# New orders of four engines' loops, and new PSUM banks, in a six-layer windowed transformer

## The diff under test

The PSUM banks of the layers are handed out anew, and the waits that guard a bank or a buffer follow from that and from the new orders. In the loops of TensorE, ScalarE, VectorE and GpSimd the same steps stand in another order. A turn now projects tile n-1, works on the attention of tile n-1 and n-2, and on the FFN of tile n-3. Half 0 of the heads runs ahead: its transposes and scores stand in the turn that projects the tile, and its values and output projection one turn later; the values and output projection of half 1 come another turn later. On ScalarE, the squares of the queries' half 0 stand at the end of the turn before. The instructions, their shapes and their number stay.

```diff
@@ -214,16 +214,16 @@
-        pq = (bank(2), bank(1))
-        pk = (bank(6), bank(4))
-        trq = (bank(3), bank(6))
-        trk = (bank(5), bank(0))
-        sc = (bank(7), bank(0))
-        prt = (bank(5), bank(3))
-        yp = tuple(ps[:, BANK * b:BANK * b + 2 * BANK] for b in (4, 0))
-        xwp, op = bank(2)[:, 0:2 * P], bank(4)[:, 0:P]
-        x2p, xnp, w2p = bank(7)[:, 0:P], bank(3)[:, 0:P], bank(3)[:, 0:P]
-        hgp, hap = bank(1)[:, 0:3 * P], bank(7)[:, 0:3 * P]
+        pq = (bank(0), bank(7))
+        pk = (bank(5), bank(3))
+        trq = (bank(6), bank(2))
+        trk = (bank(5), bank(1))
+        sc = (bank(5), bank(6))
+        prt = (bank(0), bank(7))
+        yp = tuple(ps[:, BANK * b:BANK * b + 2 * BANK] for b in (4, 6))
+        xwp, op = bank(0)[:, 0:2 * P], bank(4)[:, 0:P]
+        x2p, xnp, w2p = bank(1)[:, 0:P], bank(1)[:, 0:P], bank(3)[:, 0:P]
+        hgp, hap = bank(2)[:, 0:3 * P], bank(1)[:, 0:3 * P]
...
@@ -640,10 +645,13 @@
                 if full(e):
                     need(pe, "g_pn%d" % h, e)
                     if h == 0:
-                        need(pe, "a_KT0", e)
+                        need(pe, "v_qq0", e + 1)
+                        need(pe, "a_sqq0", e + 1)
+                        need(pe, "a_xw", e)
                     if h == 1:
-                        need(pe, "a_QT0", e)
-                        need(pe, "a_xnT", e - 1)
+                        need(pe, "v_qq1", e + 1)
+                        need(pe, "a_sqq1", e + 1)
+                        need(pe, "a_y1", e - 1)
                     transposed(prt[h], half_of(pr, e, h)).then_inc(S["t_pT%d" % h], 1)
             def values(e, h):
...
@@ -712,23 +718,22 @@
             def gate(e):
                 if full(e):
-                    need(pe, "v_qq1", e + 2)
-                    need(pe, "a_sqq1", e + 2)
-                    need(pe, "a_y1", e)
+                    need(pe, "a_gel", e - 1)
+                    need(pe, "a_QT1", e + 1)
                     hidden(e, 1, hgp, "t_hg")
             def up(e):
                 if full(e):
-                    need(pe, "v_lnx", e)
-                    need(pe, "v_ms0", e + 1)
+                    need(pe, "a_xnT", e)
                     hidden(e, 0, hap, "t_ha")
             def down(e):
                 if full(e):
                     need(pe, "v_h", e)
                     pe.wait_ge(s_w2, 48 * (layer(e) + 1))
-                    need(pe, "a_pT1", e + 1)
-                    need(pe, "a_xnT", e)
+                    need(pe, "v_xa", e - 1)
+                    need(pe, "v_kk1", e + 2)
+                    need(pe, "a_sqk1", e + 2)
                     c = low(e)
                     for j, (k0, kn) in enumerate(FCH):
                         o = (slot(e) * 3 + j) * P
...
@@ -744,29 +749,29 @@
-            for n in range(3, E + 5):
-                output(n - 5, 0)
-                output(n - 5, 1)
-                queries(n - 3, 1)
-                ffn_tokens(n - 5)
-                keys_by_channel(n - 4, 0)
-                queries_by_channel(n - 4, 0)
-                keys(n - 3, 1)
-                keys_by_channel(n - 4, 1)
-                windows(n - 3)
-                queries_by_channel(n - 4, 1)
-                scores(n - 4, 0)
-                normed_by_channel(n - 5)
-                scores(n - 4, 1)
-                keys(n - 3, 0)
-                gate(n - 5)
-                up(n - 5)
-                queries(n - 3, 0)
-                probs_by_key(n - 4, 0)
-                probs_by_key(n - 4, 1)
-                values(n - 4, 0)
-                values(n - 4, 1)
-                down(n - 5)
+            for n in range(1, E + 3):
+                values(n - 3, 1)
+                queries_by_channel(n - 2, 1)
+                queries(n - 1, 0)
+                keys(n - 1, 0)
+                keys(n - 1, 1)
+                keys_by_channel(n - 2, 1)
+                queries(n - 1, 1)
+                output(n - 3, 1)
+                probs_by_key(n - 2, 0)
+                scores(n - 2, 1)
+                ffn_tokens(n - 3)
+                values(n - 2, 0)
+                windows(n - 1)
+                output(n - 2, 0)
+                normed_by_channel(n - 3)
+                keys_by_channel(n - 1, 0)
+                queries_by_channel(n - 1, 0)
+                gate(n - 3)
+                up(n - 3)
+                probs_by_key(n - 2, 1)
+                scores(n - 1, 0)
+                down(n - 3)
...
@@ -957,28 +962,28 @@
-            for n in range(3, E + 5):
-                norm_roots(n - 4)
-                query_squares(n - 3, 1)
-                keys_kept(n - 4, 0)
-                variance_root(n - 5)
-                queries_kept(n - 4, 0)
-                keys_kept(n - 4, 1)
-                queries_kept(n - 4, 1)
-                key_squares(n - 3, 1)
-                window_tokens(n - 3)
-                ffn_normed(n - 5)
-                exponentials(n - 4, 0)
-                exponentials(n - 4, 1)
-                gelu_tables(n - 5)
-                gelu(n - 5)
-                probs_kept(n - 4, 0)
-                key_squares(n - 3, 0)
-                probs_kept(n - 4, 1)
-                query_squares(n - 3, 0)
-                values_kept(n - 4, 0)
-                values_kept(n - 4, 1)
-                exp_tables(n - 5)
+            for n in range(E + 3):
+                values_kept(n - 3, 1)
+                key_squares(n - 1, 0)
+                key_squares(n - 1, 1)
+                keys_kept(n - 2, 1)
+                queries_kept(n - 2, 1)
+                query_squares(n - 1, 1)
+                probs_kept(n - 2, 0)
+                norm_roots(n - 1)
+                values_kept(n - 2, 0)
+                variance_root(n - 3)
+                exponentials(n - 2, 1)
+                gelu_tables(n - 3)
+                ffn_normed(n - 3)
+                keys_kept(n - 1, 0)
+                queries_kept(n - 1, 0)
+                gelu(n - 3)
+                probs_kept(n - 2, 1)
+                window_tokens(n - 1)
+                exp_tables(n - 3)
+                exponentials(n - 1, 0)
+                query_squares(n, 0)
...
@@ -1300,29 +1305,29 @@
-            for n in range(3, E + 5):
-                inverse_norms(n - 4)
-                attention_residual(n - 5)
-                ffn_statistics(n - 5)
-                query_norms(n - 3, 1)
-                inverse_deviation(n - 5)
-                ffn_normalised(n - 5)
-                rotary_queries(n - 3, 1)
-                score_maxima(n - 4, 0)
-                scores_below_max(n - 4, 0)
-                score_maxima(n - 4, 1)
-                scores_below_max(n - 4, 1)
-                inverse_sums(n - 4, 0)
-                inverse_sums(n - 4, 1)
-                rotary_keys(n - 3, 1)
-                key_norms(n - 3, 1)
-                hidden_gated(n - 5)
-                key_norms(n - 3, 0)
-                rotary_keys(n - 3, 0)
-                query_norms(n - 3, 0)
-                rotary_queries(n - 3, 0)
-                guarded_norms(n - 3)
-                ffn_residual(n - 5)
+            for n in range(1, E + 3):
+                inverse_sums(n - 2, 0)
+                rotary_queries(n - 1, 0)
+                query_norms(n - 1, 0)
+                key_norms(n - 1, 0)
+                rotary_keys(n - 1, 0)
+                key_norms(n - 1, 1)
+                query_norms(n - 1, 1)
+                attention_residual(n - 3)
+                guarded_norms(n - 1)
+                score_maxima(n - 2, 1)
+                ffn_statistics(n - 3)
+                inverse_norms(n - 1)
+                scores_below_max(n - 2, 1)
+                inverse_deviation(n - 3)
+                ffn_normalised(n - 3)
+                inverse_sums(n - 2, 1)
+                rotary_queries(n - 1, 1)
+                rotary_keys(n - 1, 1)
+                hidden_gated(n - 3)
+                score_maxima(n - 1, 0)
+                scores_below_max(n - 1, 0)
+                ffn_residual(n - 3)
...
@@ -1383,18 +1388,18 @@
-            for n in range(2, E + 4):
-                queries_rotated(n - 4, 0)
-                normed_keys(n - 4, 0)
-                normed_queries(n - 4, 0)
-                normed_keys(n - 4, 1)
-                normed_queries(n - 4, 1)
+            for n in range(1, E + 3):
                 queries_rotated(n - 3, 1)
-                scaled_tables(n - 2)
-                probabilities(n - 4, 0)
-                probabilities(n - 4, 1)
+                normed_queries(n - 3, 1)
                 keys_rotated(n - 3, 1)
-                keys_rotated(n - 3, 0)
+                scaled_tables(n - 1)
+                normed_keys(n - 3, 1)
+                probabilities(n - 3, 0)
+                queries_rotated(n - 2, 0)
+                keys_rotated(n - 2, 0)
+                normed_keys(n - 2, 0)
+                normed_queries(n - 2, 0)
+                probabilities(n - 3, 1)
```

(55 more changed lines are left out.)

## The computation

```python
for i in range(6):
    x = attn_layer(shift_tokens(x), Wqkv[i], q_scale[i], k_scale[i], Wo[i]) + x
    x = ffn_layer(shift_tokens(x), ln_g[i], ln_b[i], W1[i], b1[i], W2[i], b2[i]) + x

def attn_layer(x, ...):             # 16 heads of 64, windows of 32 tokens
    q, k, v = split(x @ Wqkv)
    q, k = l2norm(q) * qs, l2norm(k) * ksc
    q, k = rotary(q), rotary(k)     # cos and sin times a scale of the position
    sim = q @ k(own window and the one before).T * 8, masked
    return softmax(sim) @ v @ Wo

def ffn_layer(x, ...):
    a, gate = split(layernorm(x) @ W1 + b1)   # 341 wide each
    return a * gelu(gate) @ W2 + b2
```

## The kernel as it stood

| | us |
|---|---|
| time, median of 3 runs | 518.4 (517.02 to 519.35) |
| time of the profiled execution | 519.99 |
| its span on the slowest core | 517.6 (cores: 511.9 to 517.6) |
| TensorE matmul busy in the span | 446.9 (86%) |
| VectorE busy | 383.8 (74%) |
| ScalarE busy | 333.1 (64%) |
| GpSimd busy | 234.5 (45%) |
| chain that ended last, by engine | PE 54%, DVE 18%, issue 10%, POOL 10%, ACT 6% |

### One profiled run, no edit

One profiled execution on the slowest core, in us unless ns is written; L12 is line 12 of the kernel. 1 busy time (PEld: TensorE's weight loads), 2 busy tenths in 40 slices (PEclk: granted clock), 3 DMA queues, 4 the chain that ended last, 5 costly groups with the idle time before them and its releaser, 6 DMA issues.

```text
span 517.6 us, 10526 instructions; the slowest of 8 cores (511.9 to 517.6 us)
## 1 busy us (share of the span) xinstructions
PE 446.9 (86%) x3482; PEld 315.3 (61%) x3482; DVE 383.8 (74%) x947; ACT 333.1 (64%) x620; POOL 234.5 (45%) x224
## 2 busy tenths in 40 slices
PE   2699999925999988589999999999999999999873
PEld 2365554512577667357767767776776776776762
DVE  3846575457578967957898998997898898889633
ACT  1346776413557867556787787786786778768553
POOL 4000000014566555556556656656757566664410
PEclk9999999977899999989999999999999999999886
DMA  5742633300000200100200220011200000000000
GB/s 152 202 150 81 180 108 83 121 0 0 1 1 13 81 3 2 40 13 2 82 1 3 44 70 22 0 30 25 82 2 25 18 1 3 2 1 2 1 1 15
DMA packets 22000, 21.54 MB, mean 42 GB/s; under 512 B 7230, under 2 KB 19132, under 8 KB 21052
## 3 DMA queue, kind: packets, MB, share of 16 engines
q1 hardware_dynamic: 21516, 20.41, 13.3%
q10 hardware_dynamic: 432, 0.46, 0.3%
HBM read 20.67 MB, written 0.20 MB: 40 GB/s over the span
## 4 chain that ended last, share of the span: by engine, by line
PE 54%; DVE 18%; issue 10%; POOL 10%; ACT 6%; DMA 1%; DVEq 0%; POOLq 0%; SPq 0%; ACTq 0%
PE ps L684 9%; PE ps L404 8%; PE ps L634 7%; PE ps L668 5%; PE ps L496 5%; PE ps L548 5%; POOL arena L1380 4%; PE ps L735 2%; PE ps L529 2%; PE ps L510 2%; PE ps L480 2%; DVE small L1198 2%; PE ps L629 2%; DVE small L1183 2%; POOL arena L1356 2%
## 5 line engine op out<-in xcount | busy, mean ns | idle before, releaser
L404 PE MATMUL ps<-ident,arena 128*128 128x128 f32 x511 | 87.6, 294 | 46.0 <-POOL arena L1380 13.4
L404 PEld LDWEIGHTS ps<-ident,arena 128*128 128x128 f32 x511 | 59.7, 146 | 86.3 <-POOL arena L1380 29.2
L548 PE MATMUL ps<-wqk,xa 128*128 128x512 f32 x156 | 85.2, 634 | 1.4 <-ACT xa L850 1.4
L1350 POOL TENSOR_TENSOR arena<-arena 128x512 f32<-128x512 f32 x38 | 48.2, 1269 | 55.2 <-DVE arena L1134 55.2
L684 PE MATMUL ps<-arena,wvo 128*128 128x128 f32 (+1 forms) x608 | 71.2, 275 | 0.3 <-ACT arena L910 0.3
L684 PEld LDWEIGHTS ps<-arena,wvo 128*128 128x128 f32 x608 | 69.4, 192 | 1.0 <-ACT arena L910 1.0
L1356 POOL TENSOR_TENSOR arena<-arena 128x512 f32<-128x512 f32 x40 | 50.9, 1272 | 37.6 <-DVE arena L1144 37.4
L1380 POOL TENSOR_TENSOR arena<-arena,small 128x512 f32<-128x512 f32 (+1 forms) x38 | 35.5, 955 | 51.3 <-DVE small L1218 51.3
L858 ACT ACTIVATE arena<-ps 128x512 f32<-128x512 f32 x38 | 22.7, 598 | 42.3 <-PE ps L548 42.2
L1371 POOL TENSOR_TENSOR arena<-arena,small 128x512 f32<-128x512 f32 x40 | 41.7, 1045 | 13.6 <-DVE small L1176 13.6
L1385 POOL MEMSET arena<- 128x1024 f32 x1 | 1.0, 955 | 103.0 <-PE ps L404 103.0
(11 more groups left out here) (135 smaller groups left out, 885.4 us busy)
## 6 DMA issues: line engine op xcount, KB each, us to landing
wqk<-in_L_ffn_Wqkv SPq DMA_DIRECT2D x6, 1024.0 KB, 5.1
arena<-values_by_channel SPq DMA_DIRECT2D x4, 512.0 KB, 5.8
arena<-in_L_ffn_Wo SPq DMA_DIRECT2D x4, 512.0 KB, 7.0
w1b<-in_L_ffn_W SPq DMA_DIRECT2D x6, 341.0 KB, 3.0
arena<-const_own_mask SPq DMA_DIRECT2D x1, 1216.0 KB, 12.5
arena<-in_L_attn_x SPq DMA_DIRECT2D x4, 256.0 KB, 9.0
tabb<-values_by_channel SPq DMA_DIRECT2D x2, 512.0 KB, 6.2
wqk<-in_L_ffn_Wo SPq DMA_DIRECT2D x2, 512.0 KB, 7.8
```

The costliest lines, as they stand in the source:

```text
L404: return nc.tensor.transpose(o, i, ident[0:n, 0:n])
L548: return mm(o, tokens_in(e, 0), wqk[:, w:w + 512], start=True, stop=True)
L1350: G.tensor_tensor(q_, q_, half_of(qsn, 0, h), ALU.add).then_inc(S["g_qr%d" % h], 1)
```

## A guess before measuring

TensorE was taken as the engine with least room (busy 283.7 of 318 us). Per tile 0.8 us added less 0.6 saved, about +0.2, over 19 tiles is +4: 518.4 + 4 = 522 us, range 508 to 534.

## On the chip

Change in run time: +0.41%.

The kernel with the new orders takes 520.5 us (median of 20 runs), the one before 517.78 us (20 runs): a ratio of 1.0041, 95% interval 1.0024 to 1.0057. So it is slower by 0.4%.

The account below looks back on a forecast made before the run.

Parts of the forecast that it names:

- the time moves only by what TensorE waits in one turn: Layers' loops: operations and turn counts unchanged, so the time changes only by TensorE's waits per turn, times about 19 tiles.
- The new order saves 0.6 us per tile at the probabilities: TensorE's transposes of the probabilities no longer wait for GpSimd's scaling (gaps 0.36 and 0.35 us): 0.6 us per tile saved.
- The copy adds 0.6 to 0.7 us per tile: TensorE stands 0.6 to 0.7 us before half 0's output projection until the values are copied out of PSUM.
- The layer norm's chain ends some tenths behind its cover: ScalarE's root, VectorE's 0.77 us and further short steps end some tenths behind the half output that is to cover them.
- +0.2 us per tile: Net per tile in the layers: 0.8 us added less 0.6 us saved; +4 us over 19 tiles.
- Multiplying by 19: The net of about +0.2 us per tile was taken over 19 tiles, giving +4 us.
- The residual barely covers the next projection: Next tile's projection needs the FFN residual, behind a 0.69 us maximum and equally long subtraction; values and a transpose barely cover that.
- A tile takes 19.6 us: Length of one tile in the layers before the change: 19.6 us, from 274 us for 14 tiles.

## Looking back

### Why the prediction was right, and where its steps failed

The forecast was 522 us with slower as the likeliest; measured were 520.5 us against 517.8, +2.7 us where +4 was said. The number held, but most of its account didn't.

- **The main cause of the 0.4% wasn't in the forecast: TensorE's granted clock falls more often.** The forecast said that the time moves only by what TensorE waits in one turn. With the new orders 34 of 156 cores take over 516 us, with the old ones 7 of 164, while the quickest tenth ends at 512.5 us in both; the 16 slow cores with the lowest clocks (mean 0.952) take 518.8 us, the 56 with the highest (mean 0.967) 513.2 us. One fall, traced in another execution of the new kernel, came right behind pauses of 0.41 and 0.51 us, lasted 3.4 us at 1.2 GHz and cost 1.4 us. With four needless transposes per tile put into the first pause one core of 60 lay over 516 us, the mean clock rose from 0.9625 to 0.967, and the time was 0.9986 of the old kernel's (0.9956 to 1.0015, from two executions), at the same length of turn. So the pauses cost by the clock and not by their own length. No core of over 517 us with the new orders as they are was traced, so where its falls lie isn't shown. The Trainium skill ("TensorE: Matmul & The Clock Gate", Part 1) says that the clock is set by how busy the array has been of late, with a full and a half state; the trace agrees for these falls, with 1.00 before and 0.50 in them.
- **"The new order saves 0.6 us per tile at the probabilities": failed.** The wait is gone, as said (15.2 us of idle time before these transposes became 4.1 us), but it had no price. With the old orders and this wait alone taken away, turns stayed at 19.10 us, a wait of 1.01 us for ScalarE's copy took its place, and the kernel took 1.0056 times as long; pauses at both ends of the layers had grown to 1.9 and 2.8 us there, and the clock fell behind them in more cores.
- **"The copy adds 0.6 to 0.7 us per tile": the wait was sized nearly right (0.84 us in a whole tile, 0.41 in a half one), its price wasn't.** With most of the copy left out (0.22 us remained) the projection started 0.8 us sooner, the transpose behind waited 0.99 us instead of 0.20, and twelve tiles took the same 226.9 us.
- **"The layer norm's chain ends some tenths behind its cover": right, and it was the one wait with a price.** With the transpose taking the tile before's result (and standing in another PSUM bank, whose share wasn't measured alone), whole tiles fell from 19.23 to 18.72 us and the quickest core from 511.7 to 504.8 us. The forecast treated it as the smaller of two waits that add up. They don't: both lie between the same two points, the end of the scores of half 1 and the start of this transpose, and by these two runs the longer way between them sets the turn. That way is VectorE's maximum, statistics, inverse norms, subtraction and root refinement, 4.8 us in the turn shown.
- **"+0.2 us per tile": right in its size, for part of the tiles.** Twelve tiles of the new kernel take 226.9 against 224.4 us, +0.2 each. Multiplying by 19 failed: the last two tiles are 2.5 us quicker (half of their output projection is done a turn earlier, which may be why; this wasn't tried), the first is 2.9 us slower and the next few 2.3 us quicker. A core without a fall in the middle ends 0.3 us later, not 4.
- **"The residual barely covers the next projection": right that it fits.** No wait of TensorE for it stands among its rows.
- **"A tile takes 19.6 us": a little high.** Between the marks of the residual adds twelve tiles take 224.4 us, 18.7 each. The sum doesn't use it.

So the sign came from a sum of waits of which one had a price, and the size from a term that was left out: that both came out near was luck.

### What to carry to other kernels

When four engines run fixed orders with short slack everywhere, idle time in the rows of the busiest engine isn't a list of prices: two waits between the same two events can be one, and the price is found by taking one away and looking at the length of a turn. Compare turns in quick cores first, and then the spread of spans and granted clocks over all cores and executions, since the slowest core of eight sets the time and a change can move that spread alone. Where a pause can't be removed, harmless work on TensorE in it can be worth more than shortening it: here it took the time from 1.0041 to 0.9986 of the old kernel's.

### What the runs showed of the hardware

- Between 240 and 480 us the granted clock fell nine times, for 3.4 us each, in the traced cores that count here: once in the new kernel, behind pauses of 0.41 and 0.51 us; once with half 1's copy cut short, behind 0.41 and 0.48 us; six times, in three of four cores, with half 0's copy cut short, behind one pause of 0.85 to 0.89 us; once with the layer norm's wait taken away, behind one pause of 0.41 us. All nine stand in the turn of a half tile, none in that of a whole tile, though whole tiles have pauses of 0.84 to 1.0 us. With the old orders and the probabilities' wait taken away most tiles have a pause of 1.0 us, and none of eight cores fell there; with the first pause of the new orders filled none of eight did. So the length of a pause alone doesn't tell, and which turn of which core falls is open.
- VectorE's step L1189, on one column, takes 0.94 us (434.85 to 435.79) in the turn shown, and ends with GpSimd's L1368 (434.72 to 435.77); with the short copy it started at 434.42 and ended at 435.39, GpSimd's ended at 435.37. The same step takes 0.16 us at 488.42 us, where GpSimd stands idle. So it lasted until GpSimd was done, in the chain that sets the turn, and so it is in every tile of this core from 245 to 472 us (0.94 to 0.97 us). The Trainium skill ("SBUF — State Buffer", SBUF: two separate sides) tells of a port that a VectorE instruction with two SBUF inputs and a GpSimd instruction that reads SBUF can't hold at once, so that the later one waits for the whole of the earlier; the trace agrees. What it costs the kernel wasn't tried.
